# One launch with a long convolution, cross attention and a quantised feed-forward: steps moved between engines and places, exponentials in two halves, value bias added by VectorE

## The chip, the cores and the metric

The kernel runs on one core of a Trainium2 chip. The metric is the device time of one launch in microseconds, the median of several runs. Five engines work beside each other: TensorE (PE, with its weight loads as PEld), VectorE (DVE), ScalarE (ACT), GpSimd (POOL) and SyncE (SP), which here only issues DMAs.

## The reference

One decoder layer over x of 4 x 1024 tokens and 256 channels, with a layer norm (no scale, no shift) after each of its three parts:

```
x = layernorm(x + hyena(x))
x = layernorm(x + cross_attention(x, ctx))       # ctx: 4 x 64 tokens, 16 heads of 16
x = layernorm(x + feed_forward(x))               # inner 1024

def hyena(u):                                    # per batch
    v, x0, x1 = depthwise_conv3(u @ w_in.T + b_in)     # three times 256 channels
    for n, gate in enumerate((x0, x1)):
        v = irfft(rfft(v, 2048) * rfft(h[n], 2048))[:1024] * gate
    return v.T @ w_out.T + b_out

def cross_attention(x, ctx):
    scores = q(x) k(ctx) / sqrt(16);  attn = softmax(scores);  return (attn v(ctx)) @ W_out.T + b_out

def feed_forward(x):     # weights to {-1, 0, 1} by their mean absolute value, activations to 8 bits by row
    return bitlinear(silu(bitlinear(x, w_gate)) * bitlinear(x, w_up), w_down)
```

The filters h[n] come from a small network over time and are computed in the kernel.

## The kernel before

All three parts stand in one launch. Nothing is scheduled automatically: each engine has a program of its own, written out in the order in which it shall run, and semaphores (wait_ge, then_inc) join them. So an instruction that waits holds everything behind it on its engine.

**The long convolution** (hyena). A transform of length 2048 is split by residues modulo 8. Per batch b there are two filters, u = 2b and u + 1. For one filter: TensorE turns the 1024 x 256 input (`turn`, L424) into four banks, ScalarE copies them out (`evac_turn`, L648), VectorE and GpSimd form sums and differences of the quarters (`sums_of_quarters` L931 to L940, `turned_parts` L951 to L964 on VectorE; `turned_real_sums` L786 to L796 on GpSimd), TensorE transforms (`fwd`, L358 to L372), VectorE multiplies with the filter's spectrum, eight products j = 0 to 7 of two 128x512 instructions each (`products`, L1003, L1004), GpSimd combines each pair to a complex product in spec_y (`add_products`, L775, L776), and TensorE goes back (`inv`, L401 and L410, once for each half h of the channels). ScalarE copies part of the result (L659, L662), VectorE merges the residues in `level_one` (L1018 to L1039) and `level_two` (L1051 to L1065), and the gate multiplies the half with x0 or x1: half 0 on GpSimd (`gate_first`, L807), half 1 on VectorE (L1072). Meanwhile the next batch is projected (`project`, L433) in six tiles t (0, 1: v; 2, 3: x1; 4, 5: x0), and its three-tap convolution runs: the middle tap on ScalarE (L627, L628), the left tap on ScalarE into a buffer `left` (L637), which GpSimd adds by an accumulating DMA (`add_left`, L764), and the right tap on VectorE (`right_tap`, L984). T_X0 is 4, so tile T_X0 - 1 is the second x1 tile. The residual comes back with the output projection (L453, `add_residual` L1087); its token tile x_tok is loaded by SP, and `add_bias` (L812) adds the output bias to it with two accumulating DMAs that GpSimd issues. GpSimd also computes the layer norm's factors (`norm_factors`, L822 to L828), ScalarE its squares and the norm itself (L676, L683).

In the last batch there is no next batch to project. There the first query projections of the attention stand: `turn_rows(c)` (L512) transposes 512 finished rows, ScalarE copies them (`evac_rows`, L699), `queries(c)` (L523) projects them, and ScalarE copies the result (`evac_queries`, L711), for the chunks c = 0 to 4. Chunk c needs the rows' two evacuations (semaphore rows_evac), and its PSUM banks come from the group FB or IB.

**The attention.** After a barrier between the two parts, TensorE makes keys and values (`make_values`, L1358 and L1359: L1359 adds the value bias as a matmul with one row of ones), and 32 tiles j of 128 tokens follow. For each tile: scores (L1399), the heads' maxima and the subtraction on VectorE (`shift`, L1911, L1915), the exponential on ScalarE over 128x1024 (`exponentials`, L1601), eight transposes (`turn_prob`, L1410), their evacuation (`evac_prob`, L1607). Every pair of tiles has sums over keys (L1419), the reciprocal (L1922), its spread over the heads (L1429, evacuated at L1614), the product with the values (L1440), the normalisation (L1929) and the output projection (L1448) with the residual (L1940). TensorE runs tile j's transposes between the other steps of its neighbours. In tiles 3 to 8 ScalarE also takes the feed-forward weights' absolute sums (`weight_sum`, L1594, w_abs, six of them), which L1393 gathers at tile W_TILE. The later tiles prepare the quantisation of x (L1946; every second pair L1951, L1953).

**The feed-forward** follows for the same 32 tiles (626 to 753 us).

## Time and profile before

| | |
|---|---|
| median of 3 runs | 756.21 us (755.85 to 756.58) |
| profiled execution, its own time | 755.24 us, span 753.4 us |
| granted TensorE clock over the span | 0.98 |
| PE, PEld busy | 681.7 us (90%), 498.3 us (66%) |
| DVE busy | 638.9 us (85%) |
| ACT, POOL busy | 372.0 us (49%), 371.6 us (49%) |
| stages: convolution, attention, feed-forward | 0 to 473, 473 to 626, 626 to 753 us |

The trace is of one execution, and positions in it are microseconds from the span's start. The span is the time from the first to the last instruction; the execution's own time has 1.84 us around it. In a timeline a number in square brackets behind a row is how long the engine stood idle ahead of the instruction, with the instruction that released it. An instruction can also be long because it is held while it runs, and then nothing stands in brackets: its own duration tells. A clock of 1.00 is TensorE's full 2.4 GHz, 0.50 is 1.2 GHz.

### The profile page before, as it was taken

What the parts mean: (1) busy time and instruction counts of PE and PEld (TensorE: products, weight loads), DVE (VectorE), ACT (ScalarE), POOL (GpSimd) and SP (SyncE); (2) the same over time, 40 slices, a digit from 0 to 9 for tenths busy, and PEclk for the clock granted to TensorE, in tenths of its full rate; (3) what the DMA queues carried; (4) which work ended last, traced back from release to release, by engine and by line L of the source; (5) the groups of instructions that cost most, each with busy time, mean ns of one, the idle gap of its engine ahead of it and who ended that gap; (6) DMA issues with size and microseconds to landing.
All of it is one profiled execution on the core that took longest, in us unless ns stands there. A gap on an engine that the chain in (4) does not pass through costs nothing. (4 is left out here: it accounts for less than half of the span.)

```text
span 753.4 us, 12524 instructions
## 1 busy us (share of the span) xinstructions
PE 681.7 (90%) x4414; PEld 498.3 (66%) x4414; DVE 638.9 (85%) x1237; ACT 372.0 (49%) x689; POOL 371.6 (49%) x510
## 2 busy tenths in 40 slices
PE   6899999978999888999787999998999999999995
PEld 2488766857748766568566786656777776665664
DVE  3997787799979899898999677557899996999997
ACT  6342255211173501665013623577666667877785
POOL 0844424746145652258531561580582322877885
PEclk9999999989999999999899899999999999999999
DMA  8440047312043380233731074810000000001012
GB/s 305 125 92 1 0 115 165 57 20 37 1 83 74 96 139 0 46 67 83 138 73 57 10 190 108 292 45 2 1 2 3 2 2 2 2 10 48 30 56 86
DMA packets 34970, 50.18 MB, mean 67 GB/s; under 512 B 4729, under 2 KB 29050, under 8 KB 34652
## 3 DMA queue, kind: packets, MB, share of 16 engines
q0 software_dynamic: 7680, 16.77, 13.4%
q1 hardware_dynamic: 26364, 31.82, 13.0%
q10 hardware_dynamic: 864, 0.79, 0.4%
q8 instruction: 36, 0.59, 0.3%
q14 instruction: 26, 0.21, 0.1%
HBM read 29.46 MB, written 7.34 MB: 49 GB/s over the span
## 5 line engine op out<-in xcount | busy, mean ns | idle before, releaser
L659 ACT ACTIVATE yb<-banks 128x256 f32<-128x256 f32 x64 | 24.4, 386 | 215.1 <-PE banks L410 155.3
L401 PE MATMUL banks<-inv_m,spec_y 128*128 128x256 f32 x384 | 87.9, 381 | 8.7 <-POOL spec_y L776 8.7
L358 PE MATMUL banks<-z_cplx,fwd_m 128*128 128x256 f32 x240 | 76.1, 400 | 21.2 <-DVE z_cplx L951 15.8
L433 PE MATMUL banks<-xt_in,w_in 128*128 128x512 f32 x192 | 86.4, 606 | 1.8 <-DMA w_in<-in_w_in_t 1.8
L401 PEld LDWEIGHTS banks<-inv_m,spec_y 128*128 128x128 f32 x384 | 72.2, 190 | 21.8 <-POOL spec_y L776 12.4
L775 POOL TENSOR_TENSOR spec_y<-prod 128x256 f32<-128x256 f32 x64 | 49.5, 773 | 57.7 <-DVE prod L1004 56.6
L359 PE MATMUL banks<-z_cplx,fwd_m 128*128 128x256 f32 x240 | 74.3, 392 | 0.0
L433 PEld LDWEIGHTS banks<-xt_in,w_in 128*128 128x128 f32 x192 | 37.1, 195 | 47.2 <-issue 43.6
L358 PEld LDWEIGHTS banks<-z_cplx,fwd_m 128*128 128x128 f32 x240 | 47.0, 200 | 31.4 <-DVE z_cplx L951 17.0
L1003 DVE TENSOR_TENSOR prod<-banks,spec_h 128x512 f32<-128x512 f32 x64 | 43.9, 687 | 16.6 <-POOL spec_y L776 9.5
L359 PEld LDWEIGHTS banks<-z_cplx,fwd_m 128*128 128x128 f32 x240 | 47.8, 199 | 7.2
L1607 ACT ACTIVATE prob_t<-ps_pt 128x1024 f32<-128x1024 f32 x32 | 32.8, 1025 | 36.6 <-PE ps_pt L1410 36.6
L776 POOL TENSOR_TENSOR spec_y<-prod 128x256 f32<-128x256 f32 x64 | 49.3, 771 | 0.0
L1911 DVE TENSOR_REDUCE peak<-ps_score 128x16 f32<-128x1024 f32 x32 | 38.2, 1195 | 8.2 <-PE ps_score L1399 8.2
L1637 ACT ACTIVATE silu<-ps_score,gate_back 128x1024 f32<-128x1024 f32 x32 | 35.6, 1114 | 18.8 <-issue 17.4
L1962 DVE SCALAR_TENSOR_TENSOR w_raw<-ps_score,up_back,silu 128x1024 f32<-128x1024 f32 x32 | 41.0, 1281 | 3.6 <-ACT silu L1637 2.3
L372 PE MATMUL banks<-z,fwd_m 128*128 128x256 f32 x168 | 39.8, 392 | 4.4 <-issue 2.5
L1004 DVE TENSOR_TENSOR prod<-banks,spec_h 128x512 f32<-128x512 f32 x64 | 43.5, 679 | 0.0
L1410 PE MATMUL ps_pt<-ident,prob 128*128 128x128 f32 x256 | 34.9, 279 | 7.9 <-ACT prob L1601 7.9
L951 DVE SCALAR_TENSOR_TENSOR z_cplx<-turned_c,sums_c 128x512 f32<-128x512 f32 x60 | 39.9, 717 | 0.8 <-PE banks L359 0.8
L372 PEld LDWEIGHTS banks<-z,fwd_m 128*128 128x128 f32 x168 | 32.5, 197 | 12.1 <-POOL z L796 4.4
L1915 DVE TENSOR_TENSOR prob<-ps_score,peak 128x1024 f32<-128x1024 f32 x32 | 39.2, 1224 | 1.1
(280 smaller groups left out, 1691.5 us busy)
## 6 DMA issues: line engine op xcount, KB each, us to landing
x_tok<-in_x SPq DMA_DIRECT2D x8, 512.0 KB, 4.4
x_tok<-in_b_out POOLq DMA_DIRECT2D x8, 512.0 KB, 12.8
v_t<-left POOLq DMA_DIRECT2D x8, 511.5 KB, 5.5
x_t<-left POOLq DMA_DIRECT2D x8, 511.5 KB, 4.7
xt_in<-in_x_t SPq DMA_DIRECT2D x3, 1024.0 KB, 6.2
x_scratch<-x_tok SPq DMA_DIRECT2D x6, 512.0 KB, 4.0
x<-x_scratch SPq DMA_DIRECT2D x6, 512.0 KB, 9.3
out<-x SPq DMA_DIRECT2D x6, 512.0 KB, 2.9
```

The costliest lines, as they stand in the source:

```text
L358: mm(o, fwd_m[:, at + 2 * half + odd, :], zz[:, 0, :], start=True, stop=False)
L359: last = mm(o, fwd_m[:, at + 2 * half + 2 + odd, :], zz[:, 1, :], start=False, stop=True)
L372: last = mm(bank[:, half * D:(half + 1) * D], fwd_m[:, w + mt, :], z[:, src, mt, :], start=(mt == 0), stop=(mt == MT - 1))
L401: last = mm(bank[:, odd * 2 * P:(odd + 1) * 2 * P], spec_y[:, j + odd, part * D + h * P:part * D + (h + 1) * P], inv_m[:, o:o + 2 * P], st ...
L433: last = mm(proj_pair(b, t)[:, c * 512:(c + 1) * 512], w_in[:, k, TILES[t] * P:(TILES[t] + 1) * P], xt_in[:, k, c * 512:(c + 1) * 512], st ...
L775: nc.gpsimd.tensor_tensor(spec_y[:, j, 0:D], prod[:, s, 0:D], prod[:, s + 1, D:2 * D], ALU.subtract)
L776: nc.gpsimd.tensor_tensor(spec_y[:, j, D:2 * D], prod[:, s + 1, 0:D], prod[:, s, D:2 * D], ALU.add)\
L951: last = stt(z_cplx[:, g, odd], turned_c[:, slot], sign * factor, src[:, :, 0, :], ALU.mult, ALU.add)
L1003: tt(prod[:, s, :].rearrange("p (c d) -> p c d", c=2), spectrum, re, ALU.mult)
L1004: tt(prod[:, s + 1, :].rearrange("p (c d) -> p c d", c=2), spectrum, im, ALU.mult)\
L1915: tt(prob[:, j % 2, :].rearrange("p (r h n) -> p r h n", r=STRIPS, n=NCTX), sc, pk.unsqueeze(3).broadcast_to([P, STRIPS, HEADS // STRIPS, ...
L1962: stt(hid[:, k, :], ps_up[:], up_back[:, i // CH % 2, k:k + 1], silu[:, i % 2, :], ALU.mult, ALU.mult)\
```

## The change

In the long convolution, for the batches with a next one:

- ScalarE's left tap of tile T_X0 - 1 moves between the second and third copy of `evac_turn`; VectorE's right tap of it moves between the first and second sum of `sums_of_quarters`.
- The two `add_left` DMAs of the x0 tiles move from inside `add_products` to behind it.
- `add_bias` and the first four combinations of the next filter move ahead of the second filter's `gate_first`, the others stay behind it.

For all batches: the eighth combination (j = 7) moves from GpSimd to VectorE, which runs it right after its last product, and `level_one` waits for the last combination at its beginning where its output shares a buffer with the products.

In the last batch: queries(1) moves ahead of `turn(x0_t)`, queries(2) behind turn_rows(2), turn_rows(3) between the two halves of the inverse. ScalarE's evacuations move alike.

In the attention: the exponential runs in two halves of 512 columns, and the transposes wait for each half; the weight sums move from the end of tiles 3 to 8 to right behind the exponential of tiles 4 to 9, and L1393 from tile 10 to 11; the value bias is loaded to all 128 rows and added by VectorE in the step that copied the values.

```diff
                     turn_rows(0, FB[0:2])
                     turn_rows(1, FB[2:4])
                     queries(0, IB[0:2], [(first_level, 4 * (2 * u + 1) + n + 1) for n in range(2)])
-                    pe.wait_ge(rows_evac, DT * 2)
+                    queries(1, IB[2:4], [(first_level, 4 * (2 * u + 1) + n + 3) for n in range(2)])
                 pe.wait_ge(gated, 2 * (u + 1))
                 turn(x0_t)
                 if last_one:
-                    queries(1, IB[2:4], [(first_level, 4 * (2 * u + 1) + n + 3) for n in range(2)])
                     pe.wait_ge(query_evac, DT)
                     turn_rows(2, IB[0:2])
+                    queries(2, IB[2:4], [(query_evac, DT + t + 1) for t in range(DT)])
                 if not last_one:
                     project(b + 1, T_X0, T_ALL)
                 fwd(u + 1)
                 if not last_one:
                     pair_free(b + 1, T_ALL - 1)
                 else:
-                    pe.wait_ge(query_evac, DT * 2)
+                    pe.wait_ge(query_evac, DT * 3)
                     pe.wait_ge(rows_evac, DT * 3)
                 inv(u + 1, 0)
+                if last_one:
+                    pe.wait_ge(prod_done, 8 * 2 * B)
+                    turn_rows(3, FB[2:4])
...
-            pe.wait_ge(prod_done, 8 * 2 * B)
-            turn_rows(3, FB[2:4])
-            queries(2, FB[0:2])
             pe.wait_ge(rows_evac, DT * 4)
             turn_rows(4, FB[2:4])
-            queries(3, FB[0:2], [(query_evac, DT * 2 + t + 1) for t in range(DT)])
-            pe.wait_ge(rows_evac, DT * 5)
+            queries(3, FB[0:2])
             queries(4, IB[0:2], [(first_level, 4 * (4 * B - 1) + n + 1) for n in range(2)])
             pe.wait_ge(query_evac, DT * 4)
+            pe.wait_ge(rows_evac, DT * 5)
             out_project(B - 1, 8 * 2 * B)
...
-            def evac_turn(u):
-                for n, a in enumerate(QUARTERS):
+            def evac_turn(u, n0=0, n1=4):
+                for n, a in list(enumerate(QUARTERS))[n0:n1]:
...
-                    taps_from(b + 1, T_V, T_X0)
+                    taps_from(b + 1, T_V, T_X0 - 1)
+                    mid_tap_of(b + 1, T_X0 - 1)
                 else:
                     evac_rows(0, FB[0:2])
                     evac_rows(1, FB[2:4])
                     evac_queries(0, IB[0:2])
+                    evac_queries(1, IB[2:4])
                 act.wait_ge(z_ready, 3 * (u + ORDER) + 3)
                 act.wait_ge(z0_ready, u + ORDER + 1)
-                evac_turn(u + 1)
+                evac_turn(u + 1, 0, 2)
+                if not last_one:
+                    left_tap_of(b + 1, T_X0 - 1)
+                evac_turn(u + 1, 2, 4)
                 if last_one:
-                    evac_queries(1, IB[2:4])
                     evac_rows(2, IB[0:2])
+                    evac_queries(2, IB[2:4])
...
-            def add_products(u, first=False, left_of=None):
-                for j in range(BANKS):
-                    if left_of is not None and j in (4, 5):
-                        add_left(left_of, T_X0 + j - 4)
+            def add_products(u, first=False, j0=0, j1=BANKS - 1):
+                for j in range(j0, j1):
...
-                add_products(u + 1, left_of=None if last_one else b + 1)
+                add_products(u + 1)
+                if not last_one:
+                    for t in range(T_X0, T_ALL):
+                        add_left(b + 1, t)
                 if not last_one:
                     if b:
                         norm_factors(b - 1)
                     turned_real_sums(u + 2)
-                if last_one:
-                    add_bias(b)
+                add_bias(b)
+                if not last_one:
+                    add_products(u + 2, j1=4)
                 gate_first(u + 1, (x1_even, x1_odd)[b % 2][:, 0, :], v_t[:, 0, :], None if last_one else 4 * (u + 3))
                 if not last_one:
-                    add_bias(b)
-                if not last_one:
-                    add_products(u + 2)
+                    add_products(u + 2, j0=4)
...
+                if right_of is not None:
+                    right_tap(right_of, T_X0 - 1)
...
+                    if j == BANKS - 1:
+                        dve.wait_ge(prod_done, 8 * (u + 1))
+                        tt(spec_y[:, j, 0:D], prod[:, s, 0:D], prod[:, s + 1, D:2 * D], ALU.subtract)
+                        tt(spec_y[:, j, D:2 * D], prod[:, s + 1, 0:D], prod[:, s, D:2 * D], ALU.add).then_inc(y_ready, 1)
...
-                    dve.wait_ge(y_ready, 8 * u + 7)
+                    dve.wait_ge(y_ready, 8 * (u + 1))
...
-                if at:
-                    dve.wait_ge(y_ready, 8 * (u + 1))
...
-                    for t in range(T_V, T_X0):
+                    for t in range(T_V, T_X0 - 1):
                         right_tap(b + 1, t)
-                turned_sums(u + 1)
+                turned_sums(u + 1, None if last_one else b + 1)
...
-W_TILE = 10
+W_TILE = 11
...
-              (bk, d["bk"]), (bv, d["bv"]), (bo, d["bo"].broadcast_to([P, D]))]
+              (bk, d["bk"]), (bv, d["bv"].broadcast_to([P, D])), (bo, d["bo"].broadcast_to([P, D]))]
...
-                        mm(out, ctx_2[:, k, b].rearrange("p r n -> p (r n)"), wv[:, k, :], start=(k == 0), stop=False)
-                    last = mm(out, ones[0:1, :], bv[:, :], start=False, stop=True)
+                        last = mm(out, ctx_2[:, k, b].rearrange("p r n -> p (r n)"), wv[:, k, :],
+                                  start=(k == 0), stop=(k == DT - 1))
...
-                pe.wait_ge(exp_done, j + 1)
                 if j:
                     pe.wait_ge(pt_evac, j)
                 else:
                     pe.wait_ge(v_ready, 2 * B)
                 for h in range(PAIRS):
+                    if h % (PAIRS // 2) == 0:
+                        pe.wait_ge(exp_done, 2 * j + 1 + h // (PAIRS // 2))
...
-                fn(prob[:, j % 2, :], prob[:, j % 2, :], ACT.Exp, scale=DH ** -0.5).then_inc(exp_done, 1)
+                for n in range(2):
+                    half = prob[:, j % 2, n * HALF:(n + 1) * HALF]
+                    fn(half, half, ACT.Exp, scale=DH ** -0.5).then_inc(exp_done, 1)
...
+                if j - 4 in range(6):
+                    weight_sum((j - 4) // 2, (j - 4) % 2)
...
-                if j - 3 in range(6):
-                    weight_sum((j - 3) // 2, (j - 3) % 2)
...
-                        nc.vector.tensor_copy(
-                            v_pairs[rows, b, :, r * DH:(r + 1) * DH],
-                            ps_pt[rows, b * D:(b + 1) * D].rearrange("p (h r n) -> p h r n", r=2, n=DH)[:, :, r, :]).then_inc(v_ready, 1)
+                        head = lambda part: part.rearrange("p (h r n) -> p h r n", r=2, n=DH)[:, :, r, :]
+                        tt(v_pairs[rows, b, :, r * DH:(r + 1) * DH], head(ps_pt[rows, b * D:(b + 1) * D]), head(bv[rows, :]), ALU.add)\
+                            .then_inc(v_ready, 1)
```

On GpSimd, in the second batch, the order before, from the fifth combination of the second filter to the eighth (spec_y; x_t<-left is add_left's DMA of an x0 tile):

```order
L764 DMA x_t<-left 128x1023 [waits right_added]
L775 TENSOR_TENSOR spec_y<-prod 128x256 [waits prod_done]
L776 TENSOR_TENSOR spec_y<-prod 128x256
L764 DMA x_t<-left 128x1023 [waits right_added]
L775 TENSOR_TENSOR spec_y<-prod 128x256 [waits prod_done]
```

and from the end of the sums for the next filter on (z; v_t is the gate's product, x_tok the token tile):

```order
L796 TENSOR_TENSOR z<-z,s 128x512 [waits z4_ready]
L807 TENSOR_TENSOR v_t<-yq,x_odd 128x1024 [waits tr_done,conv_done2,quarters_ready]
L812 DMA x_tok<-in_b_out 128x4x256 [waits ld_xtok0]
L812 DMA x_tok<-in_b_out 128x4x256 [waits ld_xtok1]
L775 TENSOR_TENSOR spec_y<-prod 128x256 [waits inv_done,prod_done]
L776 TENSOR_TENSOR spec_y<-prod 128x256
```

The same two places after:

```order
L778 TENSOR_TENSOR spec_y<-prod 128x256 [waits prod_done]
L779 TENSOR_TENSOR spec_y<-prod 128x256
L769 DMA x_t<-left 128x1023 [waits right_added] x2
L825 TENSOR_SCALAR rstd<-h_row_var 128x4 [waits h_squared]
L826 TENSOR_SCALAR shift<-h_row_sum 128x4
```

```order
L815 DMA x_tok<-in_b_out 128x4x256 [waits ld_xtok0]
L815 DMA x_tok<-in_b_out 128x4x256 [waits ld_xtok1]
L778 TENSOR_TENSOR spec_y<-prod 128x256 [waits inv_done,prod_done]
...
L778 TENSOR_TENSOR spec_y<-prod 128x256 [waits prod_done]
L779 TENSOR_TENSOR spec_y<-prod 128x256
L810 TENSOR_TENSOR v_t<-yq,x_odd 128x1024 [waits tr_done,conv_done2,quarters_ready]
L778 TENSOR_TENSOR spec_y<-prod 128x256 [waits prod_done]
```

Both left additions now stand behind the seventh combination, and the gate stands behind the token tile's issues and four combinations.

On TensorE, in the last batch, behind queries(0), up to the forward transform, before (L424 transposes the gated x0 tiles, L512 rows, L523 projects queries, L372 begins the transform):

```order
L424 MATMUL banks<-ident,x_t 128x128 [waits gated,rows_evac]
L424 MATMUL banks<-ident,x_t 128x128 x15
L523 MATMUL banks<-spec_h,left 128x512 [waits first_level,rows_evac]
L523 MATMUL banks<-spec_h,left 128x512
L523 MATMUL banks<-spec_h,left 128x512 [waits first_level]
L523 MATMUL banks<-spec_h,left 128x512
L512 MATMUL banks<-ident,spec_h 128x128 [waits ld_rows0,query_evac]
L512 MATMUL banks<-ident,spec_h 128x128 x7
L372 MATMUL banks<-z,fwd_m 128x256 [waits x_read,z0_ready]
```

and after, from the second pair of matmuls of queries(1) on:

```order
L523 MATMUL banks<-spec_h,left 128x512 [waits first_level]
L523 MATMUL banks<-spec_h,left 128x512
L424 MATMUL banks<-ident,x_t 128x128 [waits gated]
L424 MATMUL banks<-ident,x_t 128x128 x15
L512 MATMUL banks<-ident,spec_h 128x128 [waits ld_rows0,query_evac]
L512 MATMUL banks<-ident,spec_h 128x128 x7
L523 MATMUL banks<-spec_h,left 128x512 [waits query_evac,rows_evac]
L523 MATMUL banks<-spec_h,left 128x512
L523 MATMUL banks<-spec_h,left 128x512 [waits query_evac]
L523 MATMUL banks<-spec_h,left 128x512
L372 MATMUL banks<-z,fwd_m 128x256 [waits x_read,z0_ready]
```

The matmuls of queries(1) changed places with the transposes, and those of queries(2) came in front of the transform.

On ScalarE, in the attention, around the first two weight sums (w_abs), before and after (prob is the exponential, prob_t the evacuated transposes, inv_all the spread reciprocals):

```order
L1601 ACTIVATE prob<-prob 128x1024 [waits shifted]
L1607 ACTIVATE prob_t<-ps_pt 128x8x128 [waits pt_mm]
L1614 ACTIVATE inv_all<-ps_inv 128x512 [waits spread_mm]
L1594 ACTIVATE w_abs,w_sum<-w_raw 128x1024 [waits ld_w0]
L1601 ACTIVATE prob<-prob 128x1024 [waits shifted]
L1607 ACTIVATE prob_t<-ps_pt 128x8x128 [waits pv_mm,pt_mm]
L1594 ACTIVATE w_abs,w_sum<-w_raw 128x1024 [waits w_sums,ld_w0]
```

```order
L1613 ACTIVATE prob<-prob 128x512 [waits shifted]
L1613 ACTIVATE prob<-prob 128x512
L1604 ACTIVATE w_abs,w_sum<-w_raw 128x1024 [waits ld_w0]
L1619 ACTIVATE prob_t<-ps_pt 128x8x128 [waits pv_mm,pt_mm]
L1613 ACTIVATE prob<-prob 128x512 [waits shifted]
L1613 ACTIVATE prob<-prob 128x512
L1604 ACTIVATE w_abs,w_sum<-w_raw 128x1024 [waits w_sums,ld_w0]
```

The sum stood between an evacuation and the next tile's exponential, and now stands between the exponential and its own tile's evacuation.

## Rows read from the trace of the kernel before

**Rows 1.** Windows: us, busy us (instructions) of PE, PEld, DVE, ACT, POOL, clock, DMA, GB/s.
```profile
0.00:473.00 473.00, 424.81 (x1708) 316.12 (x1708) 401.51 (x812) 170.62 (x339) 213.76 (x243) 0.97 0.36 83
```

**Rows 2.** Timeline of VectorE, second batch: start, us, line, operation, [idle before <-releaser].
```profile
219.41 1.28 DVE L984 SCALAR_TENSOR_TENSOR x_even<-banks,conv_w,x_even 128x1023 f32<-128x1023 f32 x1 [2.24 <-ACT left L637]
...
244.25 0.69 DVE L1003 TENSOR_TENSOR prod<-banks,spec_h 128x512 f32<-128x512 f32 x1 [0.89 <-POOL spec_y L776]
...
247.06 0.42 DVE L1024 SCALAR_TENSOR_TENSOR turned_c<-banks,yc 128x256 f32<-128x256 f32 x1 [0.70 <-POOL spec_y L776]
...
261.98 2.56 DVE L956 TENSOR_TENSOR turned_c<-sums_c 128x256 f32<-128x256 f32 x1
264.46 0.41 DVE L958 SCALAR_TENSOR_TENSOR turned_c<-sums_c 128x256 f32<-128x256 f32 x1
```

**Rows 3.** Timeline of GpSimd, the same batch.
```profile
241.93 0.85 POOL L764 DMA_DIRECT2D x_t<-left  x1
...
261.68 2.58 POOL L807 TENSOR_TENSOR v_t<-yq,x_odd 128x1024 f32<-128x1024 f32 x1 [5.56 <-DVE yq L1065]
...
266.56 1.28 POOL L812 DMA_DIRECT2D x_tok<-in_b_out  x1 [0.99 <-DMA x_tok<-in_x]
271.02 0.72 POOL L775 TENSOR_TENSOR spec_y<-prod 128x256 f32<-128x256 f32 x1 [3.19 <-DVE prod L1004]
...
275.95 0.73 POOL L776 TENSOR_TENSOR spec_y<-prod 128x256 f32<-128x256 f32 x1
...
284.71 1.17 POOL L775 TENSOR_TENSOR spec_y<-prod 128x256 f32<-128x256 f32 x1
```

**Rows 4.** Timeline of TensorE, last batch: turn, queries(1), output projection.
```profile
414.26 3.65 PE L424 MATMUL banks<-ident,x_t 128*128 128x128 f32 x16 [3.75 <-DVE x_t L1072]
417.70 4.55 PE L523 MATMUL banks<-spec_h,left 128*128 128x512 f32 x8
...
465.13 7.07 PE L453 MATMUL banks<-w_out,v_t 128*128 128x256 f32 x32
```

**Rows 5.** Windows: TensorE's clock while the last batch's L424 runs.
```profile
414.20:418.00 3.80, 3.74 (x17) 3.77 (x18) 0.69 (x1) 1.85 (x4) 1.09 (x1) 0.50 0.02 4
```

**Rows 6.** Timeline of TensorE, attention, first and last long wait beside weight sums.
```profile
508.63 1.10 PE L1410 MATMUL ps_pt<-ident,prob 128*128 128x128 f32 x8 [1.03 <-ACT prob L1601]
...
532.16 0.36 PE L1393 MATMUL ps_score<-w_sum,a_ones 128*128 128x6 f32 x2 [0.62 <-ACT w_abs L1594]
```

**Rows 7.** Timeline of TensorE, attention, a later even tile.
```profile
579.21 1.09 PE L1410 MATMUL ps_pt<-ident,prob 128*128 128x128 f32 x8 [0.27 <-ACT prob L1601]
```

**Rows 8.** DMA part of the page: KB each, median us to landing.
```profile
x_tok<-in_x SPq DMA_DIRECT2D x8, 512.0 KB, 4.4
...
x_t<-left POOLq DMA_DIRECT2D x8, 511.5 KB, 4.7
```

**Rows 9.** Source line L812, landing of its DMAs.
```profile
DMA to landing us min/median/max: 10.1/12.8/19.0
```

**Rows 10.** Timeline of VectorE, last batch.
```profile
416.87 0.69 DVE L931 TENSOR_TENSOR sums_c<-banks,xq 128x512 f32<-128x512 f32 x1 [2.76 <-ACT xq L648]
...
463.19 1.23 DVE L1072 TENSOR_TENSOR v_t<-yq,x_odd 128x1024 f32<-128x1024 f32 x1
```

**Rows 11.** Timelines of TensorE and VectorE, start of the attention.
```profile
476.11 0.69 PE L1359 MATMUL ps_pt<-w_in,a_ones 1*128 1x256 f32 x2
...
478.59 1.25 DVE L1894 COPY v_pairs<-ps_pt 64x128 f32<-64x128 f32 x4 [2.03 <-PE ps_pt L1359]
```

**Rows 12.** Timelines of ScalarE: 512-column evacuations; a weight sum.
```profile
249.66 2.07 ACT L648 ACTIVATE xq<-banks 128x512 f32<-128x512 f32 x4
...
506.48 1.06 ACT L1594 ACTIVATE w_abs<-w_raw 128x1024 f32<-128x1024 f32 x1
```

**Rows 13.** Windows over two pairs of attention tiles, columns as in the first group.
```profile
517.72:527.71 9.99, 8.13 (x113) 6.37 (x113) 7.09 (x11) 7.59 (x13) 0.00 (x0) 1.00 0.01 2
...
583.11:591.44 8.33, 8.06 (x116) 6.36 (x120) 8.08 (x14) 5.62 (x10) 3.30 (x6) 1.00 0.01 2
```

More of the change, by code:

```diff
@@ L747, in batch @@
                         norm(b - 1)
+                if last_one:
+                    evac_rows(3, FB[2:4])
                 evac_inverse(u + 1, 1)
@@ L1174, in attention_operands @@
     assert o + 2 * DT * B * NCTX <= F_BLOCKS * P
-    bo, bv = small[:, 0:D], small[0:1, D:2 * D]
+    bo, bv = small[:, 0:D], small[:, D:2 * D]
     bk = small[:, 2 * D:2 * D + DT]
```

8 lines of the change are left out of this document (3 added, 5 removed).

## Prediction

> **What bounds the kernel now.** I read the windows by stage first. The long convolution (0 to 473 us) has VectorE busy for 401.5 of 473 us [rows 1]; the attention loop is TensorE's, as its pairs of tiles show further down. So in the first stage a microsecond is worth something where VectorE waits or is held, in the second where TensorE waits, and that is where I went next, with the time lines of single engines. Four batches run in the first stage; from batch to batch the places repeat with a period of about 101 us, so I take the second one (200 to 300 us) for the first three, and the last batch, whose code differs, by itself. Three things are to be seen:
>
> - VectorE's stops in a steady batch. It waits 2.24 us ahead of a right tap for ScalarE's left tap, and 0.89 and 0.70 us behind GpSimd's combinations (L776) [rows 2]. Between two combinations on GpSimd stands a DMA issue of 0.85 us (x_t<-left) [rows 3]: each of the two issues delays every later combination.
> - VectorE held without waiting. L956, 128x256 with both inputs in SBUF, takes 2.56 us while the next one of the same size takes 0.41 [rows 2]; in that time GpSimd runs its gate, L807, for 2.58 us [rows 3]. It works the other way too: GpSimd's last combinations take 1.17 us where others take 0.73 [rows 3].
> - TensorE in the last batch. It idles 3.75 us before the 16 transposes L424, and these then take 3.65 us [rows 4] at a granted clock of 0.50, the 1.2 GHz level [rows 5]; and when the last inverse is done, rows and queries still stand before the output projection, which starts at 465.13 [rows 4].
>
> The attention's waits come in two kinds: in the tiles that also take the weights' absolute sums TensorE waits up to 1.03 us for the exponential [rows 6], in the others 0.27 us every second tile [rows 7].
>
> **The change part by part.** All is summed against the profiled execution, 755.24 us (span 753.4); the median of the runs shown is 756.21, so 0.97 us above it, and the forecast carries that difference.
>
> *Right tap and left tap (steady).* The 2.24 us of waiting [rows 2] look like a gift, but ScalarE's work up to its fourth turned quarter is the same in both orders, and VectorE's second sum needs that quarter. The tap of 1.28 us now lies between the sums. What is won is that GpSimd's own four sums, which need ScalarE's quarters as well, start before the left tap instead of behind it; they end a little sooner. I take a quarter of the tap's 1.28, -0.35 a batch; bounds 0 and -1.28 (the whole tap hidden).
>
> *Eighth combination and DMA issues.* The two issues of 0.85 us leave the row of combinations [rows 3], so VectorE's waits of 0.89 and 0.70 us go [rows 2]: -1.59. VectorE gets the eighth combination, two 128x256 with SBUF inputs, 2 x 0.41 by L958's row [rows 2] = +0.82. This sums to -0.77. For the second filter the eighth combination leaves GpSimd's two slow ones, 1.17 each [rows 3], which slowed VectorE's next sums by about as much over their normal rate (2 x 0.44 and some 0.2 of the start: -1.1); +0.82 to +1.0 for VectorE's own: -0.2. Together -0.95 a batch; bounds +0.3 (the wait remains as a wait for TensorE's inverse, VectorE pays 0.82 twice) and -1.6. The moved issues now stand ahead of the norm factors and the next batch's sums on GpSimd; the copies land in 4.7 us in the median [rows 8], ahead of the second level that needs them some 10 us on, so I cost them at nothing; were they as slow as the token tile's slowest transfer [rows 9], VectorE would wait up to 9 us there.
>
> *The gate moved between combinations.* Today it holds L956 for 2.56 - 0.41 = 2.15 us. In the new place GpSimd is free, since its fourth combination begins its last half at 275.95 and ends at 276.68 [rows 3] and the fifth comes almost 4 us later. But VectorE is then in its first level, where 128x128 sums with two SBUF inputs stand (L1028, L1029 and, behind four with PSUM inputs, L1036 to L1039). GpSimd's 2.58 us starting at 276.7 would hold L1029, so I expect a stall of 2.4 us at the new place for 2.15 at the old: +0.25 a batch. Bounds: -2.15 (it falls between) and +0.5. The Trainium skill, in "SBUF — State Buffer", section "Who interferes with whom" and the list under "SBUF: two separate sides", says that a VectorE operation with two SBUF inputs and a GpSimd operation that reads SBUF exclude one another for the whole instruction. The trace agrees (2.56 beside 2.58), and by that rule the moved gate saves nothing; if only the wait in the queue counted, the sum would be lower by 3 x 2.4 = 7.2 us, which is the third rival below.
>
> Steady batches: -0.35 - 0.95 + 0.25 = -1.05, three times: **-3.15**.
>
> *Bias adds ahead of the gate and the next products (steady).* These two DMA issues wait for the token tile; the second waits 0.99 us for it now and starts at 266.56, for 1.28 us [rows 3]. GpSimd is then free at 267.8, while the next products come from VectorE only at 271.0, after 3.19 us of GpSimd's waiting [rows 3]: no cost. This is the fourth rival's place.
>
> *Last batch.* queries(1), eight matmuls, now stand where TensorE idles 3.75 us [rows 4]. The low clock stands right behind that pause [rows 4, 5]; with the pause filled I take the transposes at half of 3.65, about 1.8. Bounds: none, or all of that. VectorE waits 2.76 us for the first turned quarter [rows 10]; ScalarE's evacuations and their latency remain, so it gains about 1.6, and the forward transform starts 1.35 earlier, as queries(2) now stands in front of it. Behind the last inverse, turn_rows(3) and queries(2), together 4.4 us of what runs before 465.13 [rows 4], are gone. Then not TensorE is last, but VectorE's final gate, which ends at 463.19 + 1.23 = 464.42 today [rows 10] and 1.4 earlier after: 463.0. Of the output projection's 32 matmuls in 7.07 us [rows 4] 24 stand behind that gate: 463.0 + 24 x 0.22 + 0.85 for the last residual = 469.2, where the stage ends at 473.03 today: **-3.85**. Bounds -2.4 (no gain at the transposes; 4.4 less TensorE, held by the gate) and -4.8.
>
> *Value bias.* Before VectorE can copy the values it waits 2.03 us for L1359 [rows 11], a matmul with one row of weights; two pairs of these, 0.69 us each [rows 11] and 0.62 by their spacing, leave that path. VectorE's adds in place of copies are of the same size. With a larger load of the bias, which lands long before: **-1.3**. Bounds -0.6 and -1.5.
>
> *Weight sums and halves (tiles 4 to 12).* A weight sum of 1.06 us [rows 12] stands in front of the exponential, and TensorE waits behind both: five waits, from 1.03 at 508.63 to 0.62 at 532.16, the others 1.03, 0.82 and 1.03, and two small ones behind them, 0.62 together: 5.15 in all [rows 6]. After the change the sum stands behind the exponential, beside transposes. In such a pair of tiles, 9.99 us long, TensorE is busy for 8.13 and ScalarE for 7.59 [rows 13], so TensorE sets the pace after the change, with ScalarE just under it: **-5.1**; bounds -2.5 and -6. Two halves cost ScalarE next to nothing: four evacuations of 512 columns take 2.07 [rows 12], two of them 1.04, against 1.06 for 1024 columns.
>
> *Halves alone (later tiles).* A pair takes 8.33, of which TensorE is busy for 8.06 and, where x is scaled too, VectorE for 8.08 [rows 13]; TensorE's wait for the exponential in it is 0.27 [rows 7]. With a first half ending some 0.5 earlier (half of 1.04) that wait goes. In the five pairs without the scaling VectorE can follow: 5 x 0.28; in the five others it runs back to back already: 5 x 0.1. **-1.9**; and 0.3 at the end of the loop. Bounds -0.8 and -3.
>
> The feed-forward stage is untouched. Sum: -3.15 - 3.85 - 1.3 - 5.1 - 1.9 - 0.3 = **-15.6**, so 739.6 against the profiled 755.24, and 740.6 against the median.
>
> **The rivals.**
> 1. *The convolution's steady batches give nothing or lose.* The gate costs +0.5, the combination's +0.3 is real, the tap gives nothing: 3 x 0.8 = +2.4 for -3.15, so 740.6 + 5.55 = 746.2. For it: VectorE is so busy that every added instruction counts. Against: the waits of 0.89 and 0.70 stand in front of it.
> 2. *ScalarE becomes the bound in the weight tiles.* Its evacuation of the transposed probabilities now waits behind the weight sum; if half of the 5.1 is given back and the later loop gains only 0.8, the time is 740.6 + 2.55 + 1.1 = 744.3. For it: a margin of 0.2 to 0.4 us in 8.
> 3. *The gate falls into a gap.* By the exclusion, if L1029 passes first and the sums behind are late enough, up to 2.15 are won in each batch instead of 0.25 lost: 740.6 - 7.2 = 733.4, half way 737. Against: the fourth combination's end and L1029 lie within 0.1 us.
> 4. *Slower: the bias issues hold up the products.* They wait for a reloaded token tile in two of the steady batches, and all combinations of the next filter stand behind them. Today such a load takes 4.4 us in the median [rows 8]; it would have landed 3.2 us before it mattered. The slowest transfer of that size in the trace takes 19.0 [rows 9]; with that the products come 11.4 late in each: 740.6 + 22.8 = 763.4. It decides from a landing of about 15.4 us on (4.4, the 3.2 of cover, and 7.8 twice for the 15.6). Nothing but that tail speaks for it.
>
> **How the numbers follow.** Forecast 0.60, rival 1 0.17, rival 2 0.12, rival 3 0.08, rival 4 0.03. The forecast's own bounds, taken together and not all at one end, are about +-3.5. The range takes in rivals 1 and 2 with their spread and rival 3 half way: 735 to 748. A measurement of this kernel tells about 0.2% (1.5 us) from no change. Every case but the fourth is faster by more than that; with 0.02 for several bounds going wrong together: faster 0.95, same 0.02, slower 0.03.
>
> **What would show it.** Right: no waits of 0.89 and 0.70 us behind GpSimd's combinations, L956 at 0.41 and a first-level sum of about 2.5 us beside the gate; the last batch's transposes in 1.9 us at a clock of 1.00; the convolution's end near 466; pairs of tiles at 8.1 us from the fourth tile on, with no wait on the exponential. Wrong: a GpSimd wait on the token tile of over 3 us, ScalarE without idle time in the weight tiles, or the last transposes still at 0.50.

## The result, and the profile after

The changed kernel takes 750.24 us in the median against 756.31 of the kernel before: a ratio of 0.9928 (95% interval 0.9906 to 0.995), 6.1 us less. The direction was forecast, but the forecast size was 15.6 us, and the time lies above the range of 735 to 748. The eight executions behind the median take 748.0 to 753.7 us, the longest four at a mean granted TensorE clock of 0.974 to 0.976, the shortest three at 0.982 to 0.985. The profiled execution has a span of 747.7 us for 753.4:

```profile
span 747.7 us, 12537 instructions
PE 680.4 (91%) x4406; PEld 497.4 (67%) x4406; DVE 641.5 (86%) x1253; ACT 374.3 (50%) x721; POOL 356.3 (48%) x494
```

By stage the two halves of the change went in opposite directions. The positions are read from the last residual of the convolution and from the transposes L1410 (L1420 after) in the timelines:

| | before | after | forecast |
|---|---|---|---|
| end of the convolution | 473.0 | 478.0 | 466.0 |
| attention and feed-forward | 280.4 | 269.7 | 271.8 |
| from the stage's start to the first transposes | 15.0 | 13.6 | 13.7 |
| tile 3 to tile 12 | 41.8 | 35.9 | 36.7 |
| tile 12 to tile 31 | 79.4 | 76.8 | 77.2 |

So the whole miss is in the convolution, and there in two batches. Between the ends of VectorE's first-filter gate (L1072 writing x_t) in consecutive batches lie 102.0, 101.1 and 101.0 us before, and 100.8, 105.8 and 105.0 after: the first steady batch gained 1.2, the second and third, whose token tile is reloaded, lost 4.8 and 4.0. Another 1.1 us is lost ahead of the first of these gates, which ends at 110.0 us before and at 111.1 after. That is scatter: in three more profiles with the convolution of before (experiments 5, 6 and 7) it ends at 112.6, 112.5 and 111.5. VectorE's timeline of the second batch shows where (columns as in [rows 2]):

```profile
220.17 1.28 DVE L991 SCALAR_TENSOR_TENSOR x_even<-banks,conv_w,x_even 128x1023 f32<-128x1023 f32 x1 [0.40 <-ACT left L637]
...
260.86 0.42 DVE L963 TENSOR_TENSOR turned_c<-sums_c 128x256 f32<-128x256 f32 x1
...
267.00 0.68 DVE L1011 TENSOR_TENSOR prod<-banks,spec_h 128x512 f32<-128x512 f32 x1
...
275.44 0.69 DVE L1010 TENSOR_TENSOR prod<-banks,spec_h 128x512 f32<-128x512 f32 x1 [6.57 <-POOL spec_y L779]
...
279.66 2.43 DVE L1038 TENSOR_TENSOR sums_c<-turned_c 128x128 f32<-128x128 f32 x1
```

Up to 261 us everything went as the steps said. The two waits behind GpSimd's combinations [rows 2] are gone, and L963, the L956 of before, is no longer held: 0.42 for 2.56 [rows 2]; the gate now holds L1038 for 2.43 instead, as forecast. The first product for the next filter is ready at 267.7 (L1011). Then VectorE waits 6.57 us at its third product. GpSimd's timeline of the same stretch names what it waits for:

```profile
260.01 1.36 POOL L815 DMA_DIRECT2D x_tok<-in_b_out  x1 [4.62 <-DMA x_tok<-in_x]
272.62 1.29 POOL L815 DMA_DIRECT2D x_tok<-in_b_out  x1 [11.25 <-DMA x_tok<-in_x]
273.40 1.27 POOL L778 TENSOR_TENSOR spec_y<-prod 128x256 f32<-128x256 f32 x1
...
279.54 2.40 POOL L810 TENSOR_TENSOR v_t<-yq,x_odd 128x1024 f32<-128x1024 f32 x1
```

The second bias DMA waits 11.25 us for the second half of the token tile, for 0.99 before [rows 3], and the combinations stand behind it. That is the fourth rival's place and its chain of waits, and the sign of being wrong that the prediction named, a GpSimd wait on the token tile of over 3 us. The DMA part of this stretch (258 to 274 us; KB, us to landing) shows the load itself:

```profile
xt_in<-in_x_t SPq DMA_DIRECT2D x1, 1024.0 KB, 13.3
x_tok<-in_x SPq DMA_DIRECT2D x1, 512.0 KB, 11.2
```

and the same stretch of the kernel before (260 to 274 us):

```profile
xt_in<-in_x_t SPq DMA_DIRECT2D x1, 1024.0 KB, 6.2
...
x_tok<-in_x SPq DMA_DIRECT2D x1, 512.0 KB, 3.8
```

The load did not meet a rare slow landing, the rival's cause: both loads of SP take two to three times as long. In the third batch (364 to 380 us) no 1 MB load stands behind the token load, but one of 256 KB and one of 1 KB, and these land late too (256 KB in 9.2 us for 4.0):

```profile
x_tok<-in_x SPq DMA_DIRECT2D x1, 512.0 KB, 10.6
...
left<-in_bq SPq DMA_DIRECT2D x1, 1.0 KB, 10.4
```

where the kernel before has 4.0 and 3.9 for the two shown. Before, the first bias DMA was issued at 264.2, held back by the gate, 1.7 us after the second load at 262.5. After, it goes out at 260.0, 1.1 us ahead of that load (261.1). The theory for the experiments (A) is that this order makes the load slow; the rivals are what SP issues 0.4 us behind it, in both kernels (B), and the left additions, which are issued later now (C).

The last batch went as forecast. TensorE's timeline there:

```profile
422.84 1.96 PE L424 MATMUL banks<-ident,x_t 128*128 128x128 f32 x16 [0.28 <-DVE x_t L1081]
...
469.01 1.89 PE L453 MATMUL banks<-w_out,v_t 128*128 128x256 f32 x8
471.78 5.45 PE L453 MATMUL banks<-w_out,v_t 128*128 128x256 f32 x24 [0.88 <-DVE v_t L1081]
```

The transposes take 1.96 us for 3.65 [rows 4], and the output projection now waits for VectorE's final gate, which ends at 471.7. From the gate's end to the stage's end 6.3 us pass for 8.6.

### The profile page after: what moved, and what is told of

It reads as the page before. It is cut to its first block and busy times, and to the rows that moved or that the text cites. A ratio compares the mean times of both kernels' runs of the same rounds, so it can differ in the third digit from the quotient of the medians.

```text
span 747.7 us, 12537 instructions
## 1 busy us (share of the span) xinstructions
PE 680.4 (91%) x4406; PEld 497.4 (67%) x4406; DVE 641.5 (86%) x1253; ACT 374.3 (50%) x721; POOL 356.3 (48%) x494
## 3 DMA queue, kind: packets, MB, share of 16 engines
q0 software_dynamic: 7680, 16.77, 13.6%
## 5 line engine op out<-in xcount | busy, mean ns | idle before, releaser
L358 PE MATMUL banks<-z_cplx,fwd_m 128*128 128x256 f32 x240 | 78.7, 412 | 28.9 <-DVE prod L1011 16.3
L401 PEld LDWEIGHTS banks<-inv_m,spec_y 128*128 128x128 f32 x384 | 73.7, 193 | 17.3 <-POOL spec_y L779 6.0
L359 PE MATMUL banks<-z_cplx,fwd_m 128*128 128x256 f32 x240 | 76.5, 402 | 0.0
L358 PEld LDWEIGHTS banks<-z_cplx,fwd_m 128*128 128x128 f32 x240 | 48.1, 206 | 41.1 <-issue 19.6
L778 POOL TENSOR_TENSOR spec_y<-prod 128x256 f32<-128x256 f32 x56 | 42.7, 763 | 60.8 <-DVE prod L1011 59.4
L433 PEld LDWEIGHTS banks<-xt_in,w_in 128*128 128x128 f32 x192 | 36.6, 194 | 46.3 <-issue 41.8
L359 PEld LDWEIGHTS banks<-z_cplx,fwd_m 128*128 128x128 f32 x240 | 49.2, 205 | 7.8
L1011 DVE TENSOR_TENSOR prod<-banks,spec_h 128x512 f32<-128x512 f32 x64 | 43.4, 679 | 0.0
L779 POOL TENSOR_TENSOR spec_y<-prod 128x256 f32<-128x256 f32 x56 | 42.6, 761 | 0.0
L372 PE MATMUL banks<-z,fwd_m 128*128 128x256 f32 x168 | 38.3, 381 | 2.9 <-issue 2.5
L1979 DVE TENSOR_REDUCE h_peak<-w_raw 128x1 f32<-128x1024 f32 x32 | 39.0, 1220 | 1.1
L372 PEld LDWEIGHTS banks<-z,fwd_m 128*128 128x128 f32 x168 | 31.5, 190 | 10.8 <-POOL z L799 3.4
## 6 DMA issues: line engine op xcount, KB each, us to landing
x_tok<-in_b_out POOLq DMA_DIRECT2D x8, 512.0 KB, 11.8
```

Of the source, the lines that this page charges most:

```text
L358: mm(o, fwd_m[:, at + 2 * half + odd, :], zz[:, 0, :], start=True, stop=False)
L359: last = mm(o, fwd_m[:, at + 2 * half + 2 + odd, :], zz[:, 1, :], start=False, stop=True)
L372: last = mm(bank[:, half * D:(half + 1) * D], fwd_m[:, w + mt, :], z[:, src, mt, :], start=(mt == 0), stop=(mt == MT - 1))
L401: last = mm(bank[:, odd * 2 * P:(odd + 1) * 2 * P], spec_y[:, j + odd, part * D + h * P:part * D + (h + 1) * P], inv_m[:, o:o + 2 * P], st ...
L433: last = mm(proj_pair(b, t)[:, c * 512:(c + 1) * 512], w_in[:, k, TILES[t] * P:(TILES[t] + 1) * P], xt_in[:, k, c * 512:(c + 1) * 512], st ...
L778: nc.gpsimd.tensor_tensor(spec_y[:, j, 0:D], prod[:, s, 0:D], prod[:, s + 1, D:2 * D], ALU.subtract)
```

## Experiments

All ratios are against the kernel before, run beside each kernel on the same chip, with the 95% interval in brackets. A ratio is not that of the two medians, and the two can differ by up to 0.2%.

**1. Both waits ahead of the first bias DMA** (the changed kernel with one edit):

```diff
                 for g in range(GROUPS):
                     pool.wait_ge(ld_xtok[g], 16 * (b + 1))
+                for g in range(GROUPS):
                     pool.dma_start(x_toks[:, g], ...
```

> The changed kernel with one edit: GpSimd waits for both token tiles ahead of the first bias DMA, instead of issuing the first one (at 260.0 in the second batch) before the second load (issued at 261.1, landed 11.5 us later) is there. Theory A: the first bias DMA, now in flight ahead of the second load, slows that load. Then it lands 4 to 5 us after its issue, GpSimd is free near 268, VectorE's wait of 6.57 us at the third product shrinks to at most 1 us, and the two batches with a reload get about 4.5 us shorter each: 741 us (740 to 743). Rival B: the load is slow because of the 1 MB load that SP issues 0.4 us behind it. Then it still lands some 11 us after its issue and both bias DMAs come behind it: 751 to 754.

742.82 us, ratio 0.9811 (0.9782 to 0.9839): A. Its GpSimd and VectorE in the second batch:

```profile
268.05 2.69 POOL L816 DMA_DIRECT2D x_tok<-in_b_out  x2 [9.78 <-DMA x_tok<-in_x]
...
272.28 0.69 DVE L1011 TENSOR_TENSOR prod<-banks,spec_h 128x512 f32<-128x512 f32 x1 [0.52 <-POOL spec_y L779]
...
276.50 2.44 DVE L1039 TENSOR_TENSOR sums_c<-turned_c 128x128 f32<-128x128 f32 x1
```

and its loads in 262 to 276 us:

```profile
xt_in<-in_x_t SPq DMA_DIRECT2D x1, 1024.0 KB, 5.9
...
x_tok<-in_x SPq DMA_DIRECT2D x1, 512.0 KB, 3.8
```

The 1 MB load follows 0.4 us behind as ever, and both land as fast as in the kernel before. GpSimd waits 9.78 us in one piece for 4.62 and 11.25, and the load lands in time: VectorE's 6.57 us are down to 0.52.

**2. The old order on GpSimd** (the changed kernel; gate, bias DMAs, combinations):

```diff
-                add_bias(b)
-                if not last_one:
-                    add_products(u + 2, j1=4)
+                if last_one:
+                    add_bias(b)
                 gate_first(u + 1, ...)
                 if not last_one:
-                    add_products(u + 2, j0=4)
+                    add_bias(b)
+                    add_products(u + 2)
```

> The changed kernel with the order of GpSimd before: the gate first, then the bias DMAs, then the combinations (the eighth still on VectorE). Theory A: the gate holds the first bias DMA back until the second load is nearly through, so the load lands in 4 to 5 us and nobody waits: batches of about 100 us, 739.5 us (738 to 742), equal to the kernel with both waits within 2 us, since the gate holds VectorE for 2.15 us here and 2.4 us there. Rival: moving the gate itself was worth 2 us a batch; then this one is slower than the kernel with both waits by 5 to 7 us.

743.43 us, ratio 0.9833 (0.98 to 0.9866), not to be told from experiment 1: where the gate stands is worth nothing that these runs can show, as the exclusion says (a sum held for 2.44 us at L1039 there, for 2.56 at L963 here). Experiment 1 came out 1.8 us above my number, inside its range, and this one 3.9 above, outside it; the section on the hardware has what is known of that.

**3. The bias DMAs ahead, in the kernel before** (the suspected cause alone):

```diff
-                if last_one:
-                    add_bias(b)
+                add_bias(b)
                 gate_first(u + 1, ...)
-                if not last_one:
-                    add_bias(b)
```

> The kernel before with one edit: the bias DMAs stand ahead of the second filter's gate in every batch. Theory A (a bias DMA issued ahead of the second token load slows that load): the load lands about 11 us after its issue instead of 4.1, and on GpSimd the gate and all combinations stand behind it, so the two batches with a reload get 7 to 10 us longer: 770 us (766 to 776). Rival C: in the changed kernel the load was slowed by the left additions, which that kernel issues later; here they stand where they stood, the load lands in 4 to 5 us and the gate comes 4 us late at most, off the path: 755 to 759.

768.45 us, ratio 1.0156 (1.0136 to 1.0176): A, and C falls, since the left additions stand in their old place. GpSimd's timeline:

```profile
262.74 1.36 POOL L812 DMA_DIRECT2D x_tok<-in_b_out  x1 [5.08 <-DMA x_tok<-in_x]
275.00 1.29 POOL L812 DMA_DIRECT2D x_tok<-in_b_out  x1 [10.91 <-DMA x_tok<-in_x]
275.78 2.88 POOL L807 TENSOR_TENSOR v_t<-yq,x_odd 128x1024 f32<-128x1024 f32 x1
```

The wait of 10.91 us is back: the load is issued at 263.8, 1.1 us behind the bias DMA, and lands in 10.9 us, the one in the third batch in 10.4. Here the gate stands behind it too. The edit alone costs 12.3 us.

**4. The gate in two halves** (experiment 1, with two instructions of 512 columns):

```diff
-                nc.gpsimd.tensor_tensor(dst, yq[:].rearrange("p a m -> p (a m)"), gate, ALU.mult).then_inc(gated, 1)
+                flat = yq[:].rearrange("p a m -> p (a m)")
+                for n in range(2):
+                    of = slice(n * L // 2, (n + 1) * L // 2)
+                    last = nc.gpsimd.tensor_tensor(dst[:, of], flat[:, of], gate[:, of], ALU.mult)
+                last.then_inc(gated, 1)
```

> The kernel that waits for both token tiles (742.8 us), with GpSimd's gate as two instructions of 512 columns instead of one of 1024. Exclusion theory: a VectorE sum with two SBUF inputs is held for one GpSimd instruction, so the stall of 2.44 us at the first level becomes about 1.25, in three batches: 739.5 us (738 to 741.5). Rival: the port is lost for the whole gate, whatever its pieces, and the second half holds the next sum: 742 to 744.

738.48 us, ratio 0.9752 (0.9734 to 0.977), the fastest of all and inside the range. VectorE's held sum and GpSimd's gate:

```profile
273.70 2.60 POOL L813 TENSOR_TENSOR v_t<-yq,x_odd 128x512 f32<-128x512 f32 x2
...
273.82 1.35 DVE L1043 TENSOR_TENSOR sums_c<-turned_c 128x128 f32<-128x128 f32 x1
```

The sum is held for one of the two instructions, 1.35 us for 2.44; the second half runs beside VectorE's next four instructions, which have one input in PSUM, and holds nothing. By the held sum this is worth 1.1 us a batch, 3.3 in all, of the 4.3 between the medians. Between the two profiles the three batches are 1.2, 0.9 and 2.1 us shorter, and 1.1 of the last number is a stretch at the low clock in experiment 1 (see the section on the hardware).

**5. The attention's part alone**, on the kernel before (all hunks of the diff from W_TILE on, with the halves of the exponential, the weight sums and the value bias; their lines are in the diff above):

```diff
-W_TILE = 10
+W_TILE = 11
...
+                    half = prob[:, j % 2, n * HALF:(n + 1) * HALF]
+                    fn(half, half, ACT.Exp, scale=DH ** -0.5).then_inc(exp_done, 1)
...
+                if j - 4 in range(6):
+                    weight_sum((j - 4) // 2, (j - 4) % 2)
```

> The kernel before with the attention's part of the change alone (exponential in halves, weight sums behind it, value bias on VectorE). From the two traces the attention and what follows lost 10.7 us, so 745.6 us (744.5 to 746.7). Rival: part of this came from how the convolution ended, then 747 or more.

746.85 us, ratio 0.9879 (0.9864 to 0.9894), so 8.0 to 10.3 us less, between my range and the rival's 747. Its trace decides: it has 270.2 us from the convolution's end on for 280.4, a gain of 10.2; the other 0.5 of the 10.7 that I expected lies behind the last transposes. The medians show less than the two traces because the convolution, the same code, ended at 474.7 us in this profile and at 473.0 in that of before.

**6. The exponential in halves alone:**

```diff
-                fn(prob[:, j % 2, :], prob[:, j % 2, :], ACT.Exp, scale=DH ** -0.5).then_inc(exp_done, 1)
+                for n in range(2):
+                    half = prob[:, j % 2, n * HALF:(n + 1) * HALF]
+                    fn(half, half, ACT.Exp, scale=DH ** -0.5).then_inc(exp_done, 1)
```

> The kernel before with the exponential in halves and nothing else. Theory: the halves start the transposes up to 0.47 us earlier wherever TensorE waits for the exponential: -2.6 us in tiles 12 to 31, and 0.26 to 0.47 of each of seven waits in the weight tiles, -2.7: 751.0 us (750 to 752.5). Rival: in the weight tiles the weight sum ahead of the exponential is what counts and the halves give nothing there: 753.7.

752.03 us, ratio 0.995 (0.9936 to 0.9965), inside the range. TensorE's waits of 500 to 545 us (total, times, longest):

```profile
PE ps_pt L1411 <- ACT prob L1604: 2.6, 4, 0.7
PE ps_score L1393 <- ACT w_abs L1595: 0.6, 1, 0.6
```

Of the waits on the exponential four of at most 0.7 us are left for five of at most 1.03, so the halves help in the weight tiles too (41.8 to 39.8 us from tile 3 to tile 12). In the later tiles none is left: from tile 12 to tile 31 76.8 us for 79.4, the whole gain of the changed kernel there.

**7. The weight sums alone:**

```diff
+                if j - 4 in range(6):
+                    weight_sum((j - 4) // 2, (j - 4) % 2)
...
-                if j - 3 in range(6):
-                    weight_sum((j - 3) // 2, (j - 3) % 2)
```

> The kernel before with the weights' absolute sums behind the exponentials of tiles 4 to 9 (and their gathering one tile later), nothing else. The changed kernel took 35.9 us from tile 3 to tile 12 where the kernel before takes 41.8, the halves alone 39.8; if the two add up, the sums alone give -3.9 there and nothing elsewhere: 752.2 us (751.4 to 753.4). Rival: without the halves TensorE waits for the whole exponential in the weight tiles as in the later ones, some 0.3 to 0.5 us in each of nine tiles, and half of it is lost: 754.

751.39 us, ratio 0.9952 (0.9937 to 0.9967), so 2.5 to 4.8 us less, and the rival's loss of half is out. The same stretch:

```profile
PE ps_pt L1410 <- ACT prob L1601: 0.8, 3, 0.3
```

Waits of 0.3 us are left, those of the later tiles. Tile 3 to tile 12 takes 37.1 us for 41.8. The two edits overlap here: 4.7 and 2.0 alone, 5.9 together.

**8. The last batch alone** (TensorE's and ScalarE's hunks with last_one and those behind the batch loop):

```diff
+                    queries(1, IB[2:4], ...)
                 turn(x0_t)
...
+                    queries(2, IB[2:4], ...)
...
+                    turn_rows(3, FB[2:4])
```

> The kernel before with the new order of the last batch alone (queries(1) ahead of the turn, queries(2) and turn_rows(3) earlier). Prediction's term: -3.85, 752.0 us. From the traces behind the final gate 2.3 us are sure and the 1.4 us ahead of it depend on the clock that L424 gets: 751.8 to 753.6. Rival: the end is VectorE's anyway, -1 or less: 754.8 or more.

752.83 us, ratio 0.995 (0.9935 to 0.9966): -3.3 us by the medians, -3.8 by the ratio, for the term's -3.85. Its transposes:

```profile
415.62 1.97 PE L424 MATMUL banks<-ident,x_t 128*128 128x128 f32 x16 [0.24 <-DVE x_t L1073]
```

**9. The eighth combination and the left additions alone:**

```diff
+                    if j == BANKS - 1:
+                        dve.wait_ge(prod_done, 8 * (u + 1))
+                        tt(spec_y[:, j, 0:D], ...)
...
-                    if left_of is not None and j in (4, 5):
-                        add_left(left_of, T_X0 + j - 4)
```

> The kernel before with the eighth combination on VectorE and the left additions behind the combinations, nothing else. Prediction's term: -0.95 in each of three batches: 752.9 us. VectorE's waits of 0.89 and 0.70 us behind GpSimd go in any case. Rival: TensorE then starts the projection or the next inverse behind a longer pause, its clock falls and gives the gain back: 755 to 757.

752.6 us, ratio 0.9963 (0.994 to 0.9986); the interval reaches from -4.5 to -1.1 and holds the term. VectorE's waits of 0.89 and 0.70 us are gone; two short ones of 0.40 are left in that filter, which the kernel before has too. The second of them:

```profile
242.38 0.69 DVE L1004 TENSOR_TENSOR prod<-banks,spec_h 128x512 f32<-128x512 f32 x1 [0.40 <-POOL spec_y L774]
```

The rival's clock is seen in one of the three batches of the profile: behind the third one's final gate TensorE ran at the low clock, which cost 1.1 us (the rows are in the section on the hardware). Two of the ten executions took 755.8 and 760.2 us. So the gain is given back now and then, not in the median.

**10. The taps alone** (VectorE's right tap, shown, and ScalarE's left tap as in the diff of the change):

```diff
                 signal(tt(r2[:, 0], x0, x2_copy, ALU.subtract))
+                if right_of is not None:
+                    right_tap(right_of, T_X0 - 1)
```

> The kernel before with the right and left taps of the second x1 tile moved, nothing else. Prediction's term: -0.35 in each of three batches, 755.1 us, not to be told from 756.15. Bounds: 752.3 (the whole tap hidden) and 756.2.

755.61 us, ratio 1.0001 (0.9992 to 1.0011): nothing that can be measured, and the term's -1.05 lies outside the interval. VectorE's timeline shows why:

```profile
220.79 0.69 DVE L935 TENSOR_TENSOR sums_c<-banks,xq 128x512 f32<-128x512 f32 x1 [2.03 <-ACT xq L648]
221.89 1.28 DVE L990 SCALAR_TENSOR_TENSOR x_even<-banks,conv_w,x_even 128x1023 f32<-128x1023 f32 x1 [0.41 <-ACT left L637]
...
226.20 1.08 DVE L961 TENSOR_TENSOR turned_c<-sums_c 128x256 f32<-128x256 f32 x1
```

The wait of 2.24 us [rows 2] moved to the first sum, 2.03 + 0.41.

## Why the prediction was wrong

*The step that failed* is the step on the bias adds, which the sum has at zero, and with it the fourth rival's condition and price. I had the place, the queue and what stands behind it. But I took the load's landing from the kernel before, 4.4 us [rows 8], and asked only whether a rare slow transfer [rows 9] could reach 15.4; the 19.0 of that row is moreover a landing of the accumulating bias DMA itself, not of a load. The landing was not a constant: the moved step issues the first bias DMA ahead of the second load, and with that the load takes 11.2 us instead of 3.8 (experiments 1 and 3 switch it off and on). It was a mechanism of the change itself: it came in both reloaded batches of both profiles that have this order, the changed kernel's and experiment 3's, and I gave it 0.03.

The rival's price was mis-sized too. By its formula a landing of 11.2 us makes the products 3.6 late (11.2 less 4.4 and the 3.2 of cover). The two batches are 5.3 and 3.9 longer than those of experiment 1, and the second of these has 1.1 of low clock in that run, so about 5 each. The cover was the old order's. There the first product is ready at 271.0 [rows 3], behind the held L956; in the changed kernel nothing holds VectorE at that place and it is ready at 267.7, 3.3 earlier, while the load is issued only 1.3 earlier (261.13 for 262.47). So about 1.2 of the 3.2 us of cover were left, an estimate from these rows, and 11.2 - 4.4 - 1.2 makes 5.6. Over all, the edit of experiment 1 is worth 7.4 us by the medians and 8.8 by the ratios. The fourth rival came true with less than half of the 11.4 a batch that I gave it, which is why the change is still faster than before.

*The range failed* for the same reason: it took in rivals 1 to 3 and left the fourth out as a tail. With the cause removed the kernel lies at 742.8 us, inside the range and 2.2 from the forecast.

*The other terms*, each by its run or its trace:

| term | forecast | measured |
|---|---|---|
| taps, three batches | -1.05 | +0.1 (-0.6 to +0.8), experiment 10 |
| eighth combination, additions, three batches | -2.85 | -2.8 (-4.5 to -1.1), experiment 9 |
| gate moved, a batch | +0.25 | 0: the sum is held 2.15 longer than alone at either place |
| bias adds, two batches | 0 | +3.7 to +4.4 each, experiment 1 |
| last batch | -3.85 | -3.8 (-4.9 to -2.6), experiment 8 |
| value bias | -1.3 | -1.4, trace; no run has it alone |
| weight tiles | -5.1 | -5.9, trace |
| later tiles | -1.9 - 0.3 | -2.6, trace |

The measured numbers with intervals are the ratio applied to the kernel before, 756 us. The value bias has -1.35 in three profiles (the changed kernel, experiments 1 and 5). In those of experiments 2 and 4 the stretch to the first transposes took 15.3 us, so the gain was gone: a projection behind the values ran at a low clock there (in experiment 4 L1396 takes 3.68 us for 1.98). The exclusion was the step that decided the gate, and it held: the third rival, a gate that falls into a gap, did not happen by itself, and experiment 4 made it happen for half of the gate. Of the second rival nothing was seen: in a pair of weight tiles ScalarE is busy for 7.77 of 7.99 us and TensorE for all of it. The windows over such a pair and over a later one with the scaling of x, where VectorE is busy for 8.25 of 8.39 us (columns as in [rows 1]):

```profile
519.16:527.15 7.99, 7.99 (x116) 6.34 (x113) 7.08 (x11) 7.77 (x16) 0.00 (x0) 1.00 0.01 2
551.47:559.86 8.39, 8.19 (x117) 6.41 (x113) 8.25 (x15) 5.84 (x12) 8.13 (x5) 1.00 0.01 2
```

A weight pair has TensorE busy throughout at 7.99 for the 8.13 that I read before [rows 13]; that is a part of the 0.8 by which the weight tiles are above their term. The tap step was right in its place (in experiment 10 VectorE's L961 is held for 1.08 us where the same instruction, L955, was for 1.50 before) and wrong in that anything of it reaches the end.

## What to carry to other kernels

The landing time of a transfer depends on what else is in flight when it is issued: when a change moves a DMA, look for the loads that now come behind it, and do not take their landing from the kernel before. The cover of a wait has to be worked out in the new order as well, since the same change can bring the work behind it forward. On an engine that issues its DMAs in order with its arithmetic, everything that the next stage needs stands behind such a wait; let the issue wait for all of its inputs at once, or put it behind that work. Where two engines lock one another out for whole instructions, cut the long instruction of the one that has time into pieces, so that the other is held for one piece.

## What the runs showed of the hardware

A plain load of 512 KB took 3.8 us when the accumulating 512 KB DMA of GpSimd was issued 1.7 us behind it and 11.2 us when that DMA was issued 1.1 us ahead of it; SP's 1 MB load behind them went from 6.2 to 13.3 us, one of 1 KB from 3.9 to 10.4. The accumulating DMA itself takes 11.8 us in the median after and 12.8 before [rows 9]. That the order of the two decides is shown; how one slows the other is not.

A gain on VectorE can open a pause on TensorE, and behind such a pause the clock sometimes falls. In experiment 1 TensorE stands still for 2.57 and 2.15 us around the first batch's final gate, where the kernel before has 0.44, 1.77 and 0.90. Two rows of its timeline, and the window behind them:

```profile
183.61 4.13 PE L401 MATMUL banks<-inv_m,spec_y 128*128 128x256 f32 x16 [2.57 <-POOL spec_y L779]
...
191.63 7.13 PE L453 MATMUL banks<-w_out,v_t 128*128 128x256 f32 x24 [2.15 <-DVE v_t L1082]
```

```profile
194.00:196.00 2.00, 2.00 (x6) 1.64 (x5) 1.87 (x7) 0.00 (x0) 0.00 (x0) 0.50 0.00 0
```

The granted clock there is 0.50, the 1.2 GHz level; the 24 matmuls take 7.13 us where the kernel before needs 5.45, and the 21.46 us from that gate to the next one, the first-filter gate of the next batch, become 22.48. This happened in two of the three batches and in two of experiment 2, some 2 us in all each time, and is part of why both lie above their numbers. In both profiles the first of the gates also ends late, at 112.9 and 112.4 us, which is the scatter of the start told above; the rest of that gap was not settled. The pauses alone do not decide it. Experiment 9 has pauses of 0.4 and 2.15 us at this place in all three batches, and the first and the third show both outcomes:

```profile
190.92 5.45 PE L453 MATMUL banks<-w_out,v_t 128*128 128x256 f32 x24 [2.15 <-DVE v_t L1075]
...
391.33 7.13 PE L453 MATMUL banks<-w_out,v_t 128*128 128x256 f32 x24 [2.15 <-DVE v_t L1075]
```

Over the profiles of the changed kernel and of experiments 1, 2, 4 and 9, the matmuls behind a pause of 2.15 us ran at the low clock in 6 of 13 batches; behind a pause of 0.9 us, which the same place has in all other steady batches of all profiles, in none of 23. What decides between the outcomes was not settled.

The low clock of the last batch's transposes varies in the same way. With the old order there they take 3.65 us in four of the profiles (before and experiments 3, 7 and 10), 3.0 in two (5 and 6), and 1.94 in experiment 9 behind a pause of 3.14 us; with the new order they take 1.9 to 2.0 in all five. From the first-filter gate to the final gate the four need 50.3 us, the two 49.1, and the new order 48.9 to 49.2. So the 1.4 us that I took for the clock is the change's where the clock would have been lowest, and next to nothing in the other two; the 2.3 us behind the final gate are the sure part.
